# A LoRA linear layer with residual: the residual as an identity added to the weight matrix

### What is the reference?

```python
def reference(x, itok, W, b, lora_As, lora_Bs):        # x (128, 64, 1024) fp32, W (1024, 1024)
    base_out = einsum('bti,oi->bto', x, W) + b
    A  = lora_As[itok]                                  # (128, 1024, 16), 32 slots
    Bm = lora_Bs[itok]                                  # (128, 16, 1024)
    lora_out = einsum('btr,bro->bto', einsum('bti,bir->btr', x, A), Bm)
    return x + base_out + lora_out * 2.0
```

### Which lines change?

An identity is added to W's diagonal quarters B11 and B22 in PSUM, by one matmul of 256 columns for each of their four slices, with a negated identity as weights and a negated "spread" identity as the moving operand. GpSimd builds the spread identity (one fill and two selections) in x_sum's third part, and ScalarE negates it. The accumulating DMAs, the loads of x's rows in the last window and their additions are taken out; ScalarE copies C11 in the last window too.

```diff
-    CONSTANTS = 10
+    CONSTANTS = 13
     IDENT_SET = 2
+    SPREAD_SET = 5
...
+        minus_spread = sb("minus_spread", [P, E, E * P], F32R)
...
+        spread = x_sum[:, 2].rearrange("p u a b -> p (u a b)").rearrange("p (e c) -> p e c", e=E)
... (sync engine)
-            for n in range(2):
-                sp.wait_ge(x_turned_done, LAST * 2 + n + 1)
-                sp.dma_start(x_rows[:, n], tile_of(x_tiles, LAST, n)).then_inc(x_rows_loaded[n], 16)
... (GpSimd)
-            def add_x_and_store(p, n):
+            def store(p, n):
                 if n == 0:
                     pool.wait_ge(c11_done, p + 1)
                 pool.wait_ge(sum_done, p * SUMS + [C12_SUM, C22_SUM][n] + 1)
-                pool.dma_start(out_sb[:, n], tile_of(x_tiles, p, n), accum_op=ALU.add).then_inc(added[n], 16)
-                pool.wait_ge(added[n], p * 16 + 16)
                 pool.dma_start(tile_of(out_tiles, p, n), out_sb[:, n]).then_inc(stored[n], 16)
...
+            then()
+            pool.memset(spread[:, :, :], 0.0).then_inc(constants_set, 1)
+            for e in range(E):
+                then()
+                pool.affine_select(out=spread[:, e], in_=spread[:, e], compare_op=ALU.not_equal, fill=1.0,
+                                   base=e, pattern=[[-1, E * P]], channel_multiplier=E
+                                   ).then_inc(constants_set, 1)
...
             pool.wait_ge(constants_set, CONSTANTS)
+            pool.wait_ge(minus_done, 2)
... (ScalarE)
-                if not is_last(p):
-                    copy_c11(p)
+                copy_c11(p)
...
+            act.wait_ge(constants_set, SPREAD_SET)
+            nc.scalar.activation(minus_ident[:, :], ident[:, :], ACT.Copy, scale=-1.0).then_inc(minus_done, 1)
+            nc.scalar.activation(minus_spread[:, :, :], spread[:, :, :], ACT.Copy, scale=-1.0
+                                 ).then_inc(minus_done, 1)
             act.wait_ge(constants_set, CONSTANTS)
-            nc.scalar.activation(minus_ident[:, :], ident[:, :], ACT.Copy, scale=-1.0).then_inc(minus_done, 1)
... (VectorE, last window)
-                for n in range(2):
-                    dve.wait_ge(x_rows_loaded[n], 16)
-                dve.wait_ge(sum_done, LAST * SUMS + G_SUM + 1)
-                dve.wait_ge(copied, LAST * COPIES + P1_OUT + 1)
-                add_held(1, 0, P1_HELD)
-                add_held(0, 1, G_HELD)
-                add_held(1, 1, G_HELD)
...
-                nc.vector.tensor_tensor(halves(out_sb[:, 0, OH:O]), two_banks(Z_BANK), halves(x_rows[:, 0, OH:O]),
+                dve.wait_ge(sum_done, LAST * SUMS + G_SUM + 1)
+                nc.vector.tensor_tensor(halves(out_sb[:, 0, OH:O]), two_banks(Z_BANK), halves(held[:, G_HELD]),
                                         ALU.add).then_inc(sum_done, 1)
-                dve.wait_ge(lora_done, LAST * 4 + L11 + 1)
-                nc.vector.tensor_tensor(halves(out_sb[:, 0, 0:OH]), two_banks(A_BANK), halves(x_rows[:, 0, 0:OH]),
-                                        ALU.add).then_inc(c11_done, 1)
...
-                nc.vector.tensor_tensor(halves(out_sb[:, 1, 0:OH]), two_banks(V_BANK), halves(x_rows[:, 1, 0:OH]),
+                nc.vector.tensor_tensor(halves(out_sb[:, 1, 0:OH]), two_banks(V_BANK), halves(held[:, P1_HELD]),
...
-                nc.vector.tensor_tensor(halves(out_sb[:, 1, OH:O]), two_banks(A_BANK), halves(x_rows[:, 1, OH:O]),
+                nc.vector.tensor_tensor(halves(out_sb[:, 1, OH:O]), two_banks(A_BANK), halves(held[:, G_HELD]),
... (TensorE, setup)
             def turn_W(n, i, h):
                 pe.wait_ge(W_loaded[n], 16)
+                if n in (B11, B22):
+                    pe.wait_ge(minus_done, 2)
                 for kt in range(2 * h, 2 * h + 2):
...
+                    if n in (B11, B22):
+                        u = kt // E
+                        last = pe.matmul(acc[:, W_BANK[i] + kt, E * P * u:E * P * (u + 1)], minus_ident[:, :],
+                                         minus_spread[:, kt % E], start=False, stop=True, skip_group_check=True)
...
-                if h == 0:
-                    pe.wait_ge(constants_set, CONSTANTS)
-                    pe.wait_ge(minus_done, 1)
                 take_off(S1_T1, A11_B11, h).then_inc(W_set, 1)
```

More of the change, by code:

```diff
@@ L150, in cond_resid_lora @@
         B_loaded = sem("B_loaded")
-        added = [sem(f"added{n}") for n in range(2)]
         stored = [sem(f"stored{n}") for n in range(2)]
@@ L170, in cond_resid_lora @@
         sum_done = sem("sum_done")
-        x_rows_loaded = [sem(f"x_rows_loaded{n}") for n in range(2)]
-        x_rows_added = sem("x_rows_added")
         part_done = sem("part_done")
@@ L200, in cond_resid_lora @@
         LAST = PAIRS - 1
-        x_rows = x_blk[:, :, :, :, :].rearrange("p n u r k -> p n (u r k)")
         A_BANK, Z_BANK, V_BANK, X_BANK, S_BANK = 0, 2, 4, 6, 7
@@ L372, in _ @@
                 for n in range(2):
[L373 to L376, removed]
+                    store(p, n)
+            store(LAST, 0)
             pool.wait_ge(stored[0], PAIRS * 16)
@@ L602, in sum_22 @@
                                         ).then_inc(sum_done, 1)
-            def add_held(n, g, at):
-                rows = x_rows[:, n, OH * g:OH * (g + 1)]
-                nc.vector.tensor_tensor(rows, held[:, at], rows, ALU.add).then_inc(x_rows_added, 1)
             def last_window():
@@ L625, in last_window @@
                 dve.wait_ge(stored[0], LAST * 16)
-                dve.wait_ge(x_rows_added, 3)
-                nc.vector.tensor_tensor(halves(out_sb[:, 0, OH:O]), two_banks(Z_BANK), halves(x_rows[:, 0, OH:O]),
+                dve.wait_ge(sum_done, LAST * SUMS + G_SUM + 1)
+                nc.vector.tensor_tensor(halves(out_sb[:, 0, OH:O]), two_banks(Z_BANK), halves(held[:, G_HELD]),
                                         ALU.add).then_inc(sum_done, 1)
-                dve.wait_ge(lora_done, LAST * 4 + L11 + 1)
-                nc.vector.tensor_tensor(halves(out_sb[:, 0, 0:OH]), two_banks(A_BANK), halves(x_rows[:, 0, 0:OH]),
-                                        ALU.add).then_inc(c11_done, 1)
                 dve.wait_ge(lora_done, LAST * 4 + L21 + 1)
                 dve.wait_ge(stored[1], LAST * 16)
-                nc.vector.tensor_tensor(halves(out_sb[:, 1, 0:OH]), two_banks(V_BANK), halves(x_rows[:, 1, 0:OH]),
+                nc.vector.tensor_tensor(halves(out_sb[:, 1, 0:OH]), two_banks(V_BANK), halves(held[:, P1_HELD]),
                                         ALU.add).then_inc(part_done, 1)
```

### What does the profiler show before the change?

How to read it: one execution, slowest core, us unless ns; L and a number is a source line. 1 busy time by engine, 2 the same in 40 slices (tenths; PEclk the granted TensorE clock), 3 DMA queues, 4 the chain that set the end, 5 groups by cost and what they waited for, 6 DMA issues and landing times.

```text
span 716.7 us, 16263 instructions
## 1 busy us (share of the span) xinstructions
PE 706.5 (99%) x4623; PEld 654.8 (91%) x4623; DVE 617.4 (86%) x1099; ACT 341.8 (48%) x528; POOL 105.6 (15%) x149
## 2 busy tenths in 40 slices
PE   8999999999999999999999999999999999999997
PEld 8889999999999999999999999999999999999996
DVE  4899888889888889888888988888988888898874
ACT  4745543455544445554345554444555434555440
POOL 2601111011111111111101111101111110111110
PEclk9999999999999999999999999999999999999999
DMA  9539778888877778877887987788897777798753
GB/s 282 116 74 195 156 159 183 164 182 192 168 167 174 155 177 189 190 151 167 177 168 173 197 176 168 169 152 177 189 194 154 171 162 170 175 194 167 161 161 108
DMA packets 227816, 121.90 MB, mean 170 GB/s; under 512 B 206931, under 2 KB 207444, under 8 KB 227798
## 3 DMA queue, kind: packets, MB, share of 16 engines
q1 hardware_dynamic: 209794, 56.13, 39.3%
q0 software_dynamic: 18000, 65.54, 38.6%
q10 hardware_dynamic: 4, 0.01, 0.0%
HBM read 88.09 MB, written 33.55 MB: 170 GB/s over the span
## 4 chain that ended last, share of the span: by engine, by line
PE 94%; DVE 2%; SPq 1%; DMA 1%; issue 0%; ACT 0%; DVEq 0%
PE acc L741 18%; PE acc L735 18%; PE acc L738 18%; PE acc L723 12%; PE acc L727 12%; PE acc L725 12%; PE acc L774 2%; PE acc L769 2%; DMA held<-in_L_cond_W 1%; SPq L261 1%; PE acc L821 0%; DVE TB_lo L676 0%; DVE B_split L535 0%; PE acc L831 0%; PE acc L841 0%
## 5 line engine op out<-in xcount | busy, mean ns | idle before, releaser
L741 PE MATMUL acc<-TA_hi,x_lo 128*128 128x272 f32 x1024 | 212.0, 288 | 0.0
L735 PE MATMUL acc<-TA_hi,x_hi 128*128 128x272 f32 x1024 | 211.6, 288 | 0.0
L738 PE MATMUL acc<-TA_lo,x_hi 128*128 128x272 f32 x1024 | 211.3, 288 | 0.0
L735 PEld LDWEIGHTS acc<-TA_hi,x_hi 128*128 128x128 f32 x1024 | 164.8, 188 | 4.3 <-DVE TB_lo L676 0.4
L738 PEld LDWEIGHTS acc<-TA_lo,x_hi 128*128 128x128 f32 x1024 | 160.8, 188 | 0.0
L741 PEld LDWEIGHTS acc<-TA_hi,x_lo 128*128 128x128 f32 x1024 | 160.1, 189 | 0.0
L723 PE MATMUL acc<-TB_hi,x_hi 128*128 128x512 f32 x376 | 147.1, 391 | 0.0
L727 PE MATMUL acc<-TB_hi,x_lo 128*128 128x512 f32 x376 | 146.6, 390 | 0.0
L725 PE MATMUL acc<-TB_lo,x_hi 128*128 128x512 f32 x376 | 146.5, 390 | 0.0
L405 ACT ACTIVATE B_split<-B_raw 32x2048 fp32r<-32x2048 f32 x64 | 122.5, 1914 | 0.8
L391 ACT ACTIVATE x_hi<-x_turned 128x512 fp32r<-128x512 f32 x128 | 80.9, 632 | 65.6 <-PE acc L727 64.7
(11 more groups left out here) (87 smaller groups left out, 609.2 us busy)
## 6 DMA issues: line engine op xcount, KB each, us to landing
x_blk<-in_x SPq DMA_DIRECT2D x256, 128.0 KB, 6.0
out<-out_sb POOLq DMA_DIRECT2D x63, 512.0 KB, 3.7
out_sb<-in_x POOLq DMA_DIRECT2D x62, 512.0 KB, 6.1
A_raw<-in_L_cond_lora_As SPq DMA_DIRECT2D x128, 64.0 KB, 3.6
B_raw<-in_L_cond_lora_Bs SPq DMA_DIRECT2D x128, 64.0 KB, 2.1
W_lands<-in_L_cond_W SPq DMA_DIRECT2D x2, 1024.0 KB, 6.3
out_sb<-in_L_cond_W SPq DMA_DIRECT2D x1, 1024.0 KB, 5.3
held<-in_L_cond_W SPq DMA_DIRECT2D x1, 1024.0 KB, 9.1
```

What stands on the lines that cost most here:

```text
L735: pe.matmul(acc[:, at + n, 0:width], left(x_hi, i, kt), columns(i, 0, kt, n), start=start, stop=False, skip_group_check=True)
L738: pe.matmul(acc[:, at + n, 0:width], left(x_hi, i, kt), columns(i, 1, kt, n), start=False, stop=False, skip_group_check=True)
L741: last = pe.matmul(acc[:, at + n, 0:width], left(x_lo, i, kt), columns(i, 0, kt, n), start=False, stop=kt == KH - 1, skip_group_check=True)
```

### How long did it take before?

| | before |
|---|---|
| median of 3 runs | 718.22 us |
| the profiled execution | 718.52 us, span 716.7 us, granted clock 0.999 |
| PE busy | 706.5 us (99%) |
| DVE busy | 617.4 us (86%) |
| ACT busy | 341.8 us (48%) |
| POOL busy | 105.6 us (15%) |
| DMA, mean | 170 GB/s, 121.90 MB |
| accumulating DMAs out_sb<-in_x | 62 of 512 KB, 6.1 us to landing |

### What was expected?

TensorE was taken to bound the kernel nearly everywhere, so loop and end gain 0; 718.22 + 0.4 for the setup - 0.1 for a quieter last store = 718.5 us, range 717.5 to 719.8 us.

### Did it help?

About level: a run takes 0.38% more time than it did.

| | before | after |
|---|---|---|
| median | 718.14 us (8 runs, 717.72 to 718.9) | 721.0 us (8 runs, 719.95 to 724.37) |
| ratio of the times | | 1.0038, 95% interval 1.0024 to 1.0052 |
| the profiled execution | 718.52 us, span 716.7 us | 721.23 us, span 719.4 us |
| PE busy | 706.5 us | 707.4 us |
| POOL busy | 105.6 us | 51.6 us |

A forecast was written before the change was run, and what follows sets the result against it.

The forecast's parts named there:

- The loop gives nothing back: Loop: removing the 62 accumulating transfers gains 0, as TensorE is busy for all 20.00 of 20 us.
- The added matmuls take 0.12 us each: Setup: eight added matmuls of 256 columns, about 0.12 us each, 0.5 us behind B11 and 0.5 us behind B22.
- Half of them hide in the wait for the transfer into out_sb: Setup: the first 0.5 us of added matmuls fits into the 0.89 us TensorE waited for that transfer.
- the other half, with no slack behind it: Setup, behind B22: TensorE waited only 0.19 us for held, so 0.3 to 0.5 us reach the first window.
- the 0.4 us predicted: Setup: the added time counted in the forecast sum, for the added matmuls that do not hide.
- The new constants are ready ahead of W: Setup: constants ready by about 4.5 us, ahead of B11's turn at 5.87 us, so the wait costs nothing.
- the way to a slower end that the prediction named: Setup: GpSimd builds the spread identity slowly, TensorE starts B11 1 to 1.5 us late, setup shifts 2 us: 720.2 us.
- Behind TensorE's last matmul remain 4.6 us: End: from 712.07 us to the 716.7 us span, one VectorE addition and the last store, both kept; gain 0.
- 0.1 us for a quieter last store: End: the last store gets quieter, taking 0.1 us off the forecast time.

### Why was the prediction wrong?

**Main cause.** The kernel became 2.86 us slower because GpSimd's queue closes with a DRAIN (an instruction that every engine's queue has at its end) whose length depends on the transfers that GpSimd issued in the whole program, and the program's end waits for it. It took 2.72 us with 62 accumulating transfers and 63 stores, and 5.21 us with the 63 stores alone. With nothing but the accumulating transfers taken out it took 5.21 us too, and the kernel 720.24 us against 718.15 us. With twenty of the stores issued twice it took 6.84 us. With 62 transfers of 8 KB put in beside the stores it took 1.29 us, and the changed kernel 717.67 us. With the last of GpSimd's stores given to the sync engine, its DRAIN ended some 12.5 us ahead of the last landing, and the changed kernel fell from 721.0 to 717.49 us. (The kernel before was not run with its last store moved, and its DRAIN too ended 1.1 us behind the sync engine's last landing; so 717.49 against 718.14 us doesn't say that the change is worth 0.65 us.)

Point by point:

- *The loop gives nothing back, as TensorE never waits there.* Right. From 660 to 680 us TensorE is busy for 20.00 of 20 us before and after, while the share of the DMA engines fell from 0.78 to 0.30, and from the first window to the last VectorE addition both traces take 680.27 us.
- *The added matmuls take 0.12 us each.* Nearly right: 0.15 us, or 1.2 us for all eight.
- *Half of them hide in the wait for the transfer into out_sb; the other half, with no slack behind it, shifts the first window by 0.3 to 0.5 us.* The first part held: with its four matmuls done, TensorE still waited 1.47 us for that transfer. The second part is not borne out as it was put. There was slack: the turn of the last quarter began 1.29 us later (21.93 against 20.64 us), the first window 0.63 us later (32.45 against 31.82 us). Much of the 1.29 us is no work of the added matmuls, since the transfer itself was taken up 1.17 us later (17.59 against 16.42 us). With twenty stores issued twice, the changed kernel took up the transfer at 16.81 us, and its last VectorE addition began at 711.81 us, ahead of the 712.09 us of the kernel before. By the clock, the kernel before with the setup's additions alone took 718.26 us against 718.15 us. So 0.1 us is the measured size, within an interval (0.9974 to 1.0029 as a ratio) that holds 0 and also the 0.4 us predicted.
- *The new constants are ready ahead of W.* Right: at 4.01 us, ahead of 6.09 us, and the way to a slower end that the prediction named, constants that come late, did not happen.
- *Behind TensorE's last matmul remain 4.6 us, an addition and the last store, both kept, so the gain there is 0.* This is the step that failed. The 4.6 us were taken for an addition and a store's landing, while the trace of the kernel before has the sync engine's last store landed at 715.3 us and the end at 716.7 us. What ended last, before already, was GpSimd's closing DRAIN, from 713.7 to 716.4 us, and the change reached it: 5.21 us from 714.0 us on. Start 0.3 us later and length 2.5 us more give 2.8 us, against 2.7 us between the two spans.
- *0.1 us for a quieter last store.* The sync engine's last stores landed as before (medians 2.6 and 2.5 us), but GpSimd's last store landed after 2.9 us in place of 3.3 us. That is why the DRAIN began only 0.3 us later where the last addition began 0.6 us later. No run isolated it.

The predicted 718.5 us thus lacked one term of 2.1 to 2.5 us. Of the 2.86 us, the DRAIN explains 2.1 us by the run without the accumulating transfers and 2.5 us by its length. 0.4 to 0.8 us remain. How they divide between the setup, the changed last window, which was run nowhere by itself, and the scatter of executions is not settled.

The Trainium skill, page "VectorE: DVE Perf Modes", section "The DRAIN you can't avoid", puts the DRAINs that the runtime adds before and behind a program at about 12 ns on all five engines. Whether the closing DRAINs here are of that kind no run shows: they stand at a line of the kernel itself. Their length is another: 1.29 to 6.84 us on GpSimd's queue, 2.35 us on TensorE's, 0.73 us on VectorE's, 0.21 to 0.62 us on ScalarE's, and 7 ns on the sync engine's.

### What carries over to other kernels?

Read the end of a program as a stage of its own: list each queue's closing instructions with their start and length, and ask which one ends last, also where the chain of waits stops at the last addition. Where GpSimd issues transfers, its queue should end early: with the last plain store given to the sync engine, a DRAIN of 5.13 us ended 12.5 us ahead of the last landing, and the program ended 0.3 us behind that landing. A shift of half a microsecond in the setup can't be read from one pair of traces, since a load there moved by more. And work that is off the critical path can still pay for something at the end: here fewer transfers made a longer end, and 62 tiny transfers more made it 3.3 us shorter.

### What did the runs show of the hardware?

- GpSimd's closing DRAIN, for stores of 512 KB: 5.129 us after 62 transfers, 5.211 us after 63 (in three kernels alike), 6.844 us after 83, thus 0.082 us for each, also where the twenty more were issued early in the program, and whether or not the 63 were waited for. With 125 transfers it was short again: 2.715 us where half were accumulating transfers of 512 KB, 1.291 us where half were transfers of 8 KB. What makes it fall again between 83 and 125 transfers is open.
- The 1 MB load into out_sb in the setup took 5.3 to 7.0 us from issue to landing in the eight traces (5.3 us in the kernel before), and TensorE took it up at 16.42 to 18.21 us. The four matmuls that were added behind it cost 0.6 us.
- In the two traces with the latest take-up (18.04 us in the kernel before without its accumulating transfers, 18.21 us in the changed kernel with its last store moved) TensorE had waited 2.48 and 2.21 us, and the granted clock then read 0.50, the lower level of 1.2 GHz, from 20 to 22 us. In the other six it had waited 1.72 us at most, and the clock stayed at 1.00 there. The first window began at 34.45 and 34.90 us in the two, at 31.82 to 33.00 us in the six. That accounts for a part of why those two executions were long, at 724.88 and 720.74 us.
- With 33.6 MB less traffic (from 60 to 80 us, 132 in place of 176 GB/s) the loop's loads of x landed after a median of 3.6 us in place of 6.0 us, and TensorE's matmuls of 272 columns stayed at a mean of 288 ns.
